# The slot layer's normalisation moved into the output loop of the routed expert layer

## The diff under test

The normalisation of the slot layer no longer follows the output loop as a block. Four helpers hold its steps for one chunk, and they are called between the samples of the output loop: centring of chunk c after the matmuls of step 7 + 4c, its variance at step 9 + 4c, ScalarE's square and reciprocal root likewise, VectorE's multiplication after it has added the next chunk. Chunk 3 comes after the loop. The centred values lie in the bank that held the chunk's output (3 + c), the variances in bank 7 and, for chunk 3, bank 0. The scores of chunks 0 and 1 wait for two and three normalised chunks in place of four. ScalarE's table for Ln and Exp is loaded ahead of the loop's copies, and VectorE takes the sum of two biases and the absolute sums of the ternary layer's weights ahead of the loop.

```diff
--- before.py
+++ after.py
@@ -238,6 +238,27 @@
 
         def x_done(layer, c):
             return NCH * layer + c + 1 if layer < 2 else 2 * NCH + BC * (c + 1) if layer == 2 else NCH * layer + B - NCH + c + 1
+
+        def pe_cen(te, i, c, dst):
+            te.wait_ge(s_x, x_done(i - 1, c))
+            te.matmul(dst, centre_w, xT[:, cs(c)], start=True, stop=True).then_inc(s_cen, 1)
+
+        def pe_var(te, i, c, dst):
+            te.wait_ge(s_sq, NCH * i + c + 1)
+            te.matmul(dst, mean_w, nT[:, cs(c)], start=True, stop=True).then_inc(s_var, 1)
+
+        def act_square(act, i, c, src):
+            act.wait_ge(s_cen, NCH * i + c + 1)
+            act.activation(nT[:, cs(c)], src, ACT.Square).then_inc(s_sq, 1)
+
+        def act_rstd(act, link, i, c, src):
+            act.wait_ge(s_var, NCH * i + c + 1)
+            link(act.activation(nT[:, cs(c)], src, ACT.Ln, bias=eps5[:]))
+            act.activation(nT[:, cs(c)], nT[:, cs(c)], ACT.Exp, scale=-0.5).then_inc(s_rstd, 1)
+
+        def dve_normed(dve, i, c, src):
+            dve.wait_ge(s_rstd, NCH * i + c + 1)
+            dve.tensor_tensor(nT[:, cs(c)], src, nT[:, cs(c)], MUL).then_inc(s_norm, 1)
 
         def pe_norm(te, i, more=None):
             if i == 4:
@@ -1449,6 +1470,15 @@
                         mm = te.matmul(bank(3 + b // BC)[:, (b % BC) * S:(b % BC + 1) * S], ytok[:, b % 8, j, :], gT[:, b, j, :],
                                        start=(j == 0), stop=(j == ST - 1))
                     mm.then_inc(M5["out_ps"], 1)
+                if n >= 7 and n % BC == 3:
+                    pe_cen(te, 6, (n - 7) // BC, bank(3 + (n - 7) // BC))
+                if n >= 9 and n % BC == 1:
+                    c = (n - 9) // BC
+                    if c:
+                        te.wait_ge(s_rstd, NCH * 6 + c)
+                    pe_var(te, 6, c, bank(7))
+            pe_cen(te, 6, NCH - 1, bank(3 + NCH - 1))
+            pe_var(te, 6, NCH - 1, bank(0))
 
         def pe_down5(te, e):
             te.wait_ge(M0["lo"], LO_0 + FT * (e + 1))
@@ -1488,13 +1518,21 @@
                     ins_ = act.activation(dst.rearrange("p (r n) -> p r n", r=2), pair(u % 3), ACT.Gelu,
                                           bias=col("l2f_b1", u), scale=1 / W_UP)
                 ins_.then_inc(M5["act"], 1)
+            act.preload_act_table_set(LN_EXP)
             for b in range(B):
                 act.wait_ge(M5["ytok_ps"], b + 1)
                 if b >= 8:
                     act.wait_ge(M5["out_ps"], b - 7)
                 act.activation(ytok[:, b % 8, :, :], ps[0:SW, 512 * (b % 3):512 * (b % 3) + ST * D].rearrange(
                     "p (t d) -> p t d", t=ST), ACT.Copy).then_inc(M5["ytok"], 1)
-            act.preload_act_table_set(LN_EXP)
+                if b >= 8 and b % BC == 0:
+                    act_square(act, 6, (b - 8) // BC, bank(3 + (b - 8) // BC))
+                if b >= 10 and b % BC == 2:
+                    act_rstd(act, link, 6, (b - 10) // BC, bank(7))
+            act_square(act, 6, 2, bank(5))
+            act_rstd(act, link, 6, 2, bank(7))
+            act_square(act, 6, 3, bank(6))
+            act_rstd(act, link, 6, 3, bank(0))
 
         def dve_gval(dve, c):
             wide = [128, BC * E, CAP]
@@ -1565,9 +1603,17 @@
                                                  pair(3)[:, r, :].rearrange("p (b k) -> p b k", b=HALF), 1 / W_UP,
                                                  col("l2f_b2", e - 1), MUL, ADD)
                     ins_.then_inc(M5["y"], 1)
+            dve.tensor_tensor(lnw6, wcols[:, COL_AT["gru_bi"][0]:COL_AT["gru_bi"][0] + 2],
+                              wcols[:, COL_AT["gru_bh"][0]:COL_AT["gru_bh"][0] + 2], ADD)
+            loaded(dve, "l3")
+            dve.tensor_reduce(thr[:, 0:1], l3f_w[:, 0:F], AX, ADD, apply_absolute_value=True)
+            dve.tensor_reduce(thr[:, 1:2], l3f_w[:, F:2 * F], AX, ADD, apply_absolute_value=True).then_inc(F7["thr"], 1)
             for c in range(NCH):
                 dve.wait_ge(M5["out_ps"], (c + 1) * BC)
                 dve.scalar_tensor_tensor(xT[:, cs(c)], bank(3 + c), gt[:, 5:6], xT[:, cs(c)], MUL, ADD).then_inc(s_x, 1)
+                if c:
+                    dve_normed(dve, 6, c - 1, bank(3 + c - 1))
+            dve_normed(dve, 6, NCH - 1, bank(3 + NCH - 1))
 
 
 
@@ -1588,19 +1634,21 @@
                        [((k - 1) // 2, 2 * ((k - 1) % 2) + j) for j in range(2)] if k else [])
 
         def pe_layer6(te):
-            pe_norm(te, 6)
             for half, (attend, cell) in enumerate(halves()):
                 if half == 1:
                     te.wait_ge(F7["thr"], 2)
                 for it, c in attend:
                     if it:
                         te.wait_ge(X6["slots"], NCH * (it - 1) + c + 1)
+                    else:
+                        te.wait_ge(s_norm, NCH * 6 + min(c + 2, NCH))
                     for t in range(BC):
                         b = c * BC + t
                         mm = te.matmul(bank(4 + c)[:, t * S:(t + 1) * S], kq[:, tok(b)], nT[:, tok(b)], start=True, stop=True)
                     mm.then_inc(X6["s_ps"], 1)
                 if half == 0:
                     te.wait_ge(F7["thr"], 1)
+                    te.wait_ge(s_rstd, NCH * 6 + 3)
                     te.matmul(bank(7)[:, 0:2], ones[:], thr[:, 0:2], start=True, stop=True).then_inc(F7["sum"], 1)
                 for it, c in attend:
                     te.wait_ge(X6["sq"], NCH * it + c + 1)
@@ -1623,7 +1671,6 @@
                     te.matmul(bank(c), ones[:], buf[1][:, cs(c)], start=True, stop=True).then_inc(X6["u_ps"], 1)
 
         def act_layer6(act, link):
-            act_norm(act, link, 6)
             for attend, cell in halves():
                 for it, c in cell:
                     act.wait_ge(X6["u_ps"], NCH * it + c + 1)
@@ -1654,13 +1701,6 @@
                     act.preload_act_table_set(LN_EXP)
 
         def dve_layer6(dve, link):
-            dve.tensor_tensor(lnw6, wcols[:, COL_AT["gru_bi"][0]:COL_AT["gru_bi"][0] + 2],
-                              wcols[:, COL_AT["gru_bh"][0]:COL_AT["gru_bh"][0] + 2], ADD)
-            dve_norm(dve, 6)
-
-            loaded(dve, "l3")
-            dve.tensor_reduce(thr[:, 0:1], l3f_w[:, 0:F], AX, ADD, apply_absolute_value=True)
-            dve.tensor_reduce(thr[:, 1:2], l3f_w[:, F:2 * F], AX, ADD, apply_absolute_value=True).then_inc(F7["thr"], 1)
             for half, (attend, cell) in enumerate(halves()):
                 if half == 1:
                     dve.wait_ge(F7["sum"], 1)
```

## The program it belongs to

```python
x = x + jnp.tanh(g_ffn[2]) * _L2_ffn_ref(_layernorm(x), router_w, w1, b1, w2, b2)
x = x + jnp.tanh(g_xattn[3]) * _L3_xattn_ref(_layernorm(x), ctx, Wq, Wk, Wv, gru_wi, ...)
x = x + jnp.tanh(g_ffn[3]) * _L3_ffn_ref(_layernorm(x), W1, b1, W2, b2)

def _layernorm(x, eps=1e-05):
    m = jnp.mean(x, axis=-1, keepdims=True)
    v = jnp.var(x, axis=-1, keepdims=True)
    return (x - m) / jnp.sqrt(v + eps)

# _L2_ffn_ref, its last lines: the experts' results go back to their tokens
gated = y * gate_vals[..., None]
out = jnp.zeros_like(x).at[b_idx, sel_idx].add(gated)

# _L3_xattn_ref, the loop
for _ in range(3):
    sn = rmsnorm(slots, slot_norm_w)
    q = jnp.einsum('bkd,ed->bke', sn, Wq)
    scores = jnp.einsum('bkd,bmd->bkm', q, k_proj) * scale
    attn = jax.nn.softmax(scores, axis=-2)
    attn = attn / (jnp.sum(attn, axis=-1, keepdims=True) + EPS)
    updates = jnp.einsum('bkm,bmd->bkd', attn, v_proj)
    slots = gru_cell(updates, slots, ...)

# _L3_ffn_ref: the scale of the ternary weights
scale = jnp.maximum(jnp.mean(jnp.abs(w)), 1e-08)
```

## The kernel as it stood

| what | value |
|---|---|
| device time, median of 3 runs | 910.16 us (906.8 to 913.28) |
| the profiled execution: its own time, its span | 919.15 us, 917.3 us |
| TensorE matmul (PE) busy | 793.4 us, 86% |
| VectorE (DVE) busy | 619.7 us, 68% |
| ScalarE (ACT) busy | 568.6 us, 62% |
| GpSimd (POOL) busy | 287.3 us, 31% |
| chain that ended last | PE 59%, DVE 19%, ACT 13% |
| mean granted TensorE clock | 0.944 of full speed |

### One profiled run, no edit

The page is one execution under the profiler, slowest core; times in us unless marked ns, Lnnn a source line. Parts: engine busy times, 40 slices in busy tenths (PEclk is TensorE's granted clock), DMA queues, the critical chain, the costliest instruction groups (busy, mean ns, idle before and its releaser), DMA issues.

```text
span 917.3 us, 14682 instructions
## 1 busy us (share of the span) xinstructions
PE 793.4 (86%) x5833; PEld 498.2 (54%) x5833; DVE 619.7 (68%) x980; ACT 568.6 (62%) x984; POOL 287.3 (31%) x253
## 2 busy tenths in 40 slices
PE   6899999998967879999859999958998968888766
PEld 3676777775424545455459555535677844444322
DVE  4986766673567676588686688847775156777476
ACT  4997979894746766445633444445586646666473
POOL 1334333332467775440030311066940020000013
PEclk9999999999979999999959998978999979999898
DMA  7300000006100001110000000060000000000001
GB/s 261 108 24 24 22 22 25 24 25 100 22 15 22 20 24 31 26 31 2 1 0 2 1 1 0 2 232 0 2 1 1 1 0 1 0 1 0 1 0 46
DMA packets 13140, 25.69 MB, mean 28 GB/s; under 512 B 3592, under 2 KB 5264, under 8 KB 12816
## 3 DMA queue, kind: packets, MB, share of 16 engines
q1 hardware_dynamic: 8976, 16.36, 6.2%
q0 software_dynamic: 4096, 8.40, 3.7%
HBM read 23.69 MB, written 1.05 MB: 27 GB/s over the span
## 4 chain that ended last, share of the span: by engine, by line
PE 59%; DVE 19%; ACT 13%; issue 4%; POOL 2%; DMA 1%; another core or an unknown queue 1%; SPq 0%; POOLq 0%; DVEq 0%; ACTq 0%
PE ps L388 9%; PE ps L355 8%; PE ps L942 6%; PE ps L1108 3%; PE ps L1460 2%; PE ps L661 2%; DVE big L1195 2%; PE ps L1430 2%; PE ps L536 2%; ACT big L1177 1%; PE ps L1144 1%; PE ps L1075 1%; PE ps L1616 1%; PE ps L1135 1%; PE ps L1449 1%
## 5 line engine op out<-in xcount | busy, mean ns | idle before, releaser
L1049 POOL DMA_INDIRECT pe<-in_rpe,idx x128 | 134.4, 1050 | 195.9 <-PE ps L388 112.3
L436 DVE TENSOR_TENSOR big<-l1f_w,big 128x512 f16<-128x512 f32 x128 | 87.1, 691 | 42.2 <-ACT big L422 39.2
L421 ACT ACTIVATE l1f_w<-ps,wcols 128x512 f32<-128x512 f32 x128 | 90.4, 707 | 16.1 <-PE ps L355 11.7
L355 PE MATMUL ps<-vx,big 128*128 128x512 f16 x384 | 89.6, 383 | 6.3 <-DVE vx L237 3.4
L388 PEld LDWEIGHTS ps<-big 128*128 128x128 f16 x1536 | 88.3, 98 | 8.6 <-DVE big L436 1.5
L388 PE MATMUL ps<-big 128*128 128x128 f16 x1536 | 91.0, 219 | 0.9 <-DVE big L436 0.9
L422 ACT ACTIVATE big<-ps,wcols 128x512 f16<-128x512 f32 x128 | 91.1, 712 | 0.0
L355 PEld LDWEIGHTS ps<-vx,big 128*128 128x128 f16 x384 | 37.2, 99 | 54.1 <-issue 11.1
L942 PE MATMUL ps<-nT,l1f_w 128*128 128x512 f32 x128 | 57.6, 592 | 0.0
L848 ACT ACTIVATE big<-ps 128x1024 f32<-128x1024 f32 x32 | 32.7, 1023 | 38.5 <-PE ps L658 30.6
L1725 POOL TENSOR_TENSOR big<-l1f_w,big 128x512 f16<-128x512 f32 x8 | 10.5, 1327 | 138.5 <-ACT big L1762 138.5
(11 more groups left out here) (351 smaller groups left out, 1834.2 us busy)
## 6 DMA issues: line engine op xcount, KB each, us to landing
big<-in_l0x_w SPq DMA_DIRECT2D x16, 256.0 KB, 3.3
pe<-in_l2f_w SPq DMA_DIRECT2D x16, 256.0 KB, 7.0
pe<-in_rpe,idx POOLq DMA_INDIRECT x128
cT<-in_cT SPq DMA_DIRECT2D x1, 1024.0 KB, 8.2
l1f_w<-in_l1f_w SPq DMA_DIRECT2D x1, 1024.0 KB, 5.1
vx<-in_ctok SPq DMA_DIRECT2D x1, 1024.0 KB, 16.9
out_xT<-xT SPq DMA_DIRECT2D x4, 256.0 KB, 2.2
xT<-in_xT SPq DMA_DIRECT2D x1, 768.0 KB
```

The lines of the kernel that those rows point to most:

```text
L355: mm = te.matmul(bank(f), w16[:, e, a, f * 128:(f + 1) * 128], x16[:, c, b, :], start=(n == 0), stop=(n == 2))
L421: act.activation(h32[:, f, :], bank(f), ACT.Relu, bias=b, scale=1 / W_UP)
L436: dve.tensor_tensor(h16[:, k % 2, 1, f, :], h32[:, f, :], h16[:, k % 2, 0, f, :], SUB).then_inc(M0["lo"], 1)
L1049: pool.indirect_dma_start(out=pe[:, v * D:(v + 1) * D], out_offset=None, in_=ins["rpe"], in_offset=bass.IndirectOffsetOnAxis(ap=idx[:, v:v ...
```

## Measured

Change in run time: -0.49%.

The kernel after takes 906.49 us (median; 903.83 to 911.01) against 911.38 us for the kernel before on the same chip (906.8 to 915.31). The ratio is 0.9951 with a 95% interval of 0.9937 to 0.9965, which is 3.2 to 5.7 us less. The profiled execution of after has a span of 902.5 us and that of before 917.3 us. Of these 14.8 us, 10.4 lie ahead of the output loop, in code that the change doesn't touch, nearly all of them between 280 and 355 us. The loop begins at 710.9 us in this trace of before, and between 699.8 and 703.8 us in all other traces of this study, whichever kernel it is. So the two spans are not compared; the stretches from the loop on are.

The account below looks back on a forecast made before the run. TensorE was taken to bound the output loop, so only gaps of the serial normalisation could be won: the mean-square matmul 1.5 us earlier, the rest unchanged, taking the 910 us kernel to 908.6 us, between 902 and 914.

Parts of the forecast that it names:

- TensorE limits the output loop, so work put into it lengthens it: Routed experts' output loop: TensorE is the limit; each inserted centring or variance matmul costs about 0.86 us.
- The first mean-square matmul comes 1.5 us earlier: Slot layer, behind the scores: its first mean-square matmul starts near 737.5 instead of 739.03, 1.5 us earlier.
- ScalarE's chain behind the loop: Chunk 2's Ln and Exp (0.68 + 0.63), chunk 3's square (0.59) to 734.35; last variance near 735.3.
- The last piece of it: ScalarE's Ln and Exp of chunk 3 and slot square of chunk 0 end at about 737.25, hidden behind the scores.
- The absolute sums and the table load were on no path: The 1.4 us of absolute sums and the table load move, but neither was on the path before.
- ScalarE's slack in the loop absorbs the inserted work: Output loop: ScalarE's 0.5 us of slack per sample absorbs inserted work, its copies running two samples ahead of the output matmuls.
- From the mean-square matmul on, the chain is that of before: From the slot layer's first mean-square matmul on, the chain stays as before, with no further gain or loss counted.
- The term for the clock: TensorE's granted clock behind the rewritten code: no change counted in the sum, only a possible loss of some 3 us.
- The strongest way to the other side: Two last layers: shifted stages meet TensorE's low clock and take some 3 us more, 912 us; slower by over 1%: 0.03.

Follow-up runs that it names:

- the stretched kernel: Kernel after plus two extra 512-column matmuls (1.7 us) between the last variance matmul and the scores; 909.15 us, ratio 0.998 to the kernel before.

## Review

### Why the prediction was right in direction and range and too small in the gain

The change put the slot layer's normalisation into the output loop of the expert layer, chunk by chunk, and took the absolute sums of the ternary weights ahead of that loop. The prediction expected 908.6 us between 902 and 914, a gain of about 1.5 us. Measured were 906.49 us against 911.38 us of the kernel before on the same chip, ratio 0.9951 (0.9937 to 0.9965): 4.9 us, inside the range, in the direction forecast and about three times the forecast gain.

**The cause of the gain.** Two parts: TensorE waits less in the rewritten code, and its clock is low for less of the work. Both are read first from the traces between the same events. Behind the rewritten code come the slot layer's scores, its mean-square matmuls and a wait of 6.7 us for VectorE's softmax; the layer's work goes in half-steps, each with the attention of two of the four chunks and the slot update of two others. First, TensorE no longer stands idle in a serial normalisation: from the loop's first transpose to the slot layer's first mean-square matmul the time fell from 28.02 to 26.54 us, 1.5 us. Second, the unchanged work behind meets TensorE's low clock for a shorter time: three stretches behind it fell from 19.66, 59.52 and 37.02 us to 18.71, 58.73 and 35.81 us, 2.9 us together, while the one with the clock at its full level throughout stayed at 62.21 us. In a second trace of the kernel after they were 18.68, 58.72 and 35.90 us. From loop to end that makes 206.43 us before and 202.00 us after, 4.4 us.

Of these 2.9 us the 1.2 us of the last stretch can't be tied to the change: with the absolute sums alone moved ahead of the loop, and with the sums alone put back behind the normalisation, that stretch took 35.79 and 35.81 us as well, though the mean-square matmul came no earlier in them than before (29.6 and 28.2 us behind the loop's first transpose). The other two were 19.25 to 19.66 us and 59.30 to 59.52 us in the five traces in which that matmul came 28.0 us or more behind the first transpose and the 6.7 us wait was not filled.

That the clock has a part in the gain holds over the executions and not only in the traces. With the low time of an execution taken as 2 x (1 - mean granted clock) x span, 69 executions of the kernel before, on three chips, spent 108.2 us at the low clock (standard error 0.7) and 26 of the kernel after 101.3 us (0.7). Side by side on one chip it was 110 us in 17 and 101 us in 6. A line through the executions of both kernels with one slope gives 0.30 us of time for each us of low time, so these 6.9 us are worth 2.1 us, and at equal low time the kernel after is 2.6 us faster. Before rounding they add up to the difference of the two means, 4.6 us. The 2.6 is 1.1 us more than the trace gives for the rewritten stretch; how the two parts share that is not settled, as the slope is not the same in both: 0.27 in the kernel before and 0.46 in the kernel after, by which the 6.9 us would be worth 1.9 or 3.2 us.

The stretch where the clock falls first shows how it works. The windows of the kernel before and then of the kernel after:

```profile
739.00:742.90 3.90, 1.85 (x5) 0.54 (x4) 1.38 (x2) 2.52 (x4) 0.00 (x0) 1.00 0.00 0
742.90:753.10 10.20, 5.60 (x19) 4.56 (x20) 6.66 (x14) 2.58 (x4) 3.26 (x3) 0.50 0.00 1
753.10:758.50 5.40, 5.22 (x24) 3.21 (x24) 0.99 (x2) 3.72 (x7) 5.22 (x4) 1.00 0.00 0
```

```profile
727.00:732.40 5.40, 1.98 (x4) 0.68 (x4) 2.84 (x5) 3.60 (x6) 0.00 (x0) 1.00 0.00 0
732.40:739.20 6.80, 3.54 (x10) 2.54 (x11) 4.99 (x12) 0.67 (x2) 1.29 (x1) 0.50 0.00 0
739.20:745.70 6.50, 6.32 (x33) 4.29 (x32) 1.38 (x2) 5.05 (x9) 6.24 (x6) 1.00 0.00 1
```

Both kernels wait 6.7 us for VectorE's softmax here, and the clock falls in this wait in both. The clock was at half for 10.2 us in the kernel before and 6.8 us in the kernel after, but what counts is the work done before it is back: 5.60 us of busy TensorE before and 3.54 us after (3.45 us in its second trace). Half of these, 2.8 and 1.8 us, is what the half-step took above the 16.96 us that it takes at full clock (measured in the kernel before with the wait filled by seven matmuls that nothing reads), 2.7 and 1.75 us. In the kernel before with two extra matmuls ahead of the scores the clock was at half for only 6.8 us here, yet over 5.14 us of work, and the half-step took 19.42 us: the time at half clock while TensorE waited cost next to nothing.

The Trainium skill, "TensorE: Matmul & The Clock Gate", section "Part 1: The HAM clock gate", has two levels, 1.2 and 2.4 GHz, and says that throttled is the default and activity releases it. These rows agree: 0.50 and 1.00, low from within the wait, full again after work. Its section "Terms" puts the penalty at the throttled time times one half, an estimate of 3.5 us for the 6.9 us. The slope measured here, 0.30, is below one half, and the measurement decides; in the window above TensorE was busy for only 3.54 of the 6.80 us at half clock.

Point by point:

- *TensorE limits the output loop, so work put into it lengthens it.* Right. From the loop's first transpose to the start of its last output matmul the time went from 16.10 to 20.39 us for three centring and two variance matmul pairs, 4.29 us for five, which is the 0.86 us each that was forecast.
- *The first mean-square matmul comes 1.5 us earlier.* Right: 1.48 us. ScalarE's chain behind the loop (Ln, Exp, square, variance matmul, Ln, Exp, square) runs as forecast, with one wait of TensorE of 0.8 us. The last piece of it, expected to be hidden behind the scores, ended level with them: the chain that ended last runs through it (the slot square, 726.46 to 726.98 us) to the mean-square matmul at 727.03.
- *The absolute sums and the table load were on no path.* Right for the kernel before: with the sums moved alone it took 911.62 us, ratio 1.0008 (0.9995 to 1.002). But with the normalisation in the loop they would be on it. Put back behind the normalisation they made TensorE wait 1.57 us, and the kernel took 908.65 us, ratio 0.9986 (0.997 to 1.0002). The table load was not tried by itself.
- *ScalarE's slack in the loop absorbs the inserted work.* Right: its copies still had 12.4 us of idle time ahead of them, 12.3 of it ended by TensorE (12.9 before).
- *From the mean-square matmul on, the chain is that of before.* This step failed. The order of work is the same and its length isn't: 175.5 us against 178.4. The term for the clock was zero in the sum; it measured 2.9 us in the traces and about 2 to 3 us over the executions (6.9 us less low time).
- *The strongest way to the other side: the clock's low stretches shift and cost about 3 us more, 912 us.* The clock did shift against the work, and the size was near 3 us, but the sign was the other one. That the time came out inside the range owes something to its width, 902 to 914 us, as the sum itself had no term for the clock.

**What the runs say of the clock's part.** With seven matmuls that nothing reads put into the 6.7 us wait, the kernel before took 907.34 us, ratio 0.9957 (0.9938 to 0.9975): its half-step then took 16.96 us in place of 19.66. The kernel after with the same matmuls took 905.57 us, ratio 0.9947 (0.993 to 0.9964), 1.8 us apart by the medians. With the low clock taken out of that wait, the difference of the kernels is near the 1.5 us of the rewritten stretch. (In their traces the stretches from the loop on are 2.5 us apart.) Two such matmuls in the 2.2 us wait ahead of the scores showed no gain (ratio 0.9998, 0.9981 to 1.0014), but the interval leaves room for 1.7 us. With both fillings the kernel before took 909.23 us, ratio 0.9977 (0.9956 to 0.9998). With 1.7 us of such work put on the path of the kernel after, in front of the scores, it took 909.15 us, ratio 0.998 (0.9959 to 1.0), and in its trace the stretches with low clock were as long again as before: 19.63, 59.51 and 37.03 us. Coming 1.5 us later cost it 4.4 us in the trace and 2.6 us by the medians, and its low time was 104 us against 110 us of the kernel before and 101 us of the kernel after on the same chip.

What stays open: why the clock is low for less time in the kernel after. Two things changed together, the earlier start of the slot layer and the closed wait ahead of its scores. The trace of the stretched kernel speaks for the first. Its low time over the executions, 6 us below before at the old start, speaks for a share of the second, and so does the kernel with the sums alone moved, where the clock was low in the scores behind that wait and they took 3.62 us in place of 2.05. Earlier is not always shorter, either: in the traces with the 6.7 us wait filled, the kernel after comes 1.5 us earlier than the kernel before to the stretch that begins with the third iteration, and there takes 59.80 us against 58.72; its last stretch then takes 34.74 us against 36.84. And how much of the 4.9 us lies ahead of the loop was only bounded, by traces: apart from the one of the kernel before with the long span, the loop began between 699.8 and 703.8 us in all kernels of this study, with no order by kernel.

### What to carry to other kernels

When serial steps are folded into a loop that one engine bounds, the loop grows by their work (here 4.29 us for five pairs of matmuls of 0.86 us) and what is won is the engine's idle time; small work of another engine that used to hide behind those steps must move too, or it becomes the wait. Where TensorE's clock falls in a wait, as here in one of 6.7 us, a shift of the work behind it can change the time by more than the shift: 1.5 us given back cost 2.6 us by the medians. So a forecast needs a term for it with a sign that is not known beforehand; read the granted clock stretch by stretch, and how much TensorE works while it is low. Ahead of polishing such a wait, try useless matmuls in it: here seven of them gained as much as the whole change, within the intervals (ratio 0.9957), though with two more in another wait the kernel gained less (0.9977, intervals overlapping).

### What was not expected of the hardware

- Low time explains much of the scatter between executions of one kernel: in 20 executions of the kernel after it ran from 95.6 to 109.1 us and the time from 903.8 to 911.0, with a correlation of 0.88 and a slope of 0.49. In 69 executions of the kernel before the correlation was 0.71 and the slope 0.27.
- The same sixteen score matmuls behind the same 2.17 us wait took 2.05 us in one trace and 3.62 us in another, at granted clocks of 1.00 and 0.53.
- Extra work on TensorE, off the path, shortened the kernel by 0.43% (ratio 0.9957).
